# Sweep one of an edge aggregation: 4 of 16 blocks from one-hot products with the table on chip

### Which function is being tuned?

```
h = relu(layernorm(x))
agg[d] = sum over edges of edge_weight * h[src];  y = agg + eps_weight * h
y = relu(bn1(y @ w1.T)) @ w2.T * deg ** -0.5;     x = x + relu(bn2(y)) + h
h = relu(layernorm(x))
rad = silu(edge_attr_10 @ fc_w1 / sqrt(10)) * 1.679177 @ fc_w2 / 8    # one number per edge
msg = angular(h[src], edge_attr_4, four 64x64 weights) * rad
out = x + (sum of msg over the edges of each destination) / 4
```

### Which lines change?

In sweep one the blocks are taken in turns of 16. Twelve are gathered as before, now summed in pairs: the four one-hot products of two blocks write four groups of 32 output partitions of one bank, and one product with a stacked identity turns the pair and adds its halves. The other four blocks are not gathered. The table g stays in on-chip memory (49 tiles of 128 rows); each of their 16 chunks of 128 edges is turned into weights A[source, destination] for a window of 8 destinations, by one product of two one-hot matrices that VectorE makes (source modulo 128; source tile and destination, times the edge weight) and a copy by ScalarE, and 49 products of 128 by 128 with 128 by 256 multiply A with the table. The product with fc_w2 leaves TensorE: VectorE multiplies and reduces. Degrees are counted by one-column products per block and one product per four blocks. The edges of a block are laid out chunk by chunk, the attributes come in by fours of blocks, and there are 404 blocks instead of 408. Preparation makes the added index tables; the degrees no longer pass through memory before they are used. Sweep two has the same operations, in turns of 16.

```diff
-HALVES = 2
-UNROLL = HALVES * SLOTS
+MACRO = 16
+QUADS = MACRO // SLOTS
+DENSE = 4
+GATHERED = MACRO - DENSE
 REAL_SB = -(-E // SB_EDGES)
-STEPS = -(-REAL_SB // UNROLL)
-SB = STEPS * UNROLL
+SB = -(-REAL_SB // SLOTS) * SLOTS
+TURNS = SB // MACRO
+LAST_SB = SB - TURNS * MACRO
+assert LAST_SB == SLOTS and TURNS * MACRO * SB_EDGES <= E
+GROUPS = SB // SLOTS
+RUNS = TURNS * GATHERED + LAST_SB
+CHUNKS = DENSE * J
+ALL_CHUNKS = TURNS * CHUNKS
+WD = 8
...
+        self.g_res = self.big[:, 2 * NPAD:4 * NPAD].rearrange("p (t f) -> p t f", f=D)
...
+        self.sel0 = sb("sel0", [P, SLOTS, J, W])
...
+        hidden, sums = m.ps[0][:, 0:2 * P], m.ps[1][:, 0:D]
+        looked_up = [m.ps[2 + b][:, 0:NTILES * WD] for b in range(2)]
+        dense, denseT = m.ps[4][:, 0:D], m.ps[4][:, D:2 * D].rearrange("p (k n) -> p k n", k=2)
+        deg, count = m.ps[5][0:HI, 0:P], m.ps[0][:, 2 * P:2 * P + 1]
+        sumsT = [m.ps[6 + b][:, 0:4 * W].rearrange("p (k s n) -> p k s n", k=2, s=2) for b in range(2)]
+        look_ups = {u: range(3 * u - 3, 3 * u) for u in range(1, 5)} | {5: range(12, CHUNKS)}
+        products = {u: range(7 * u - 42, 7 * u - 35) for u in range(6, 13)}
+        additions = {13: range(0, 4), 14: range(4, 10), 15: range(10, CHUNKS)}
...
         @block.gpsimd
...
+                if padded(i, u) or not gathered(i, u):
                     return
...
+            def look_up(r, i, c):
+                pe.wait_ge(lookup_ready, chunk_of(r, i, c) + 1)
+                pe.wait_ge(a_sb, chunk_of(r, i, c) + 1)
+                pe.sem_inc(mark_pe, 1)
+                nc.tensor.matmul(looked_up[c % 2], m.dense_lo[:, c % 2, :], m.dense_sel[:, c % 2, :],
+                                 start=True, stop=True).then_inc(build_ready, 1)
+            def multiply(r, i, tiles):
+                if tiles[0] == 0:
+                    pe.wait_ge(a_sb, chunk_of(r, i, CHUNKS) + 2)
+                    pe.wait_ge(dense_out, r * TURNS + i + 1)
+                    pe.wait_ge(dense_added, chunk_of(r, i, 0) + 1)
+                    pe.sem_inc(mark_pe, 1)
+                for t in tiles:
+                    last = nc.tensor.matmul(dense, m.dense_a[:, t, :], m.g_res[:, t, :], start=(t == 0), stop=(t == NTILES - 1))
+                if tiles[-1] == NTILES - 1:
+                    last.then_inc(main_ready, 1)
...
+                for k in range(2):
+                    for v in (u - 1, u):
+                        for odd in range(2):
+                            j, at0 = 2 * k + odd, W * (2 * (v % 2) + odd)
+                            last = nc.tensor.matmul(sums[at0:at0 + W], m.sel0[:, v % SLOTS, j, :], m.rows[:, v % SLOTS, j, :],
+                                                    start=(k == 0), stop=(k == 1))
+                last.then_inc(sums_ready, 2)
+            def turn_pair(r, i, u):
+                run = run_of(r, i, u - 1)
+                pe.wait_ge(added, run + 1)
+                pe.wait_ge(sums_sb, pair_of(r, i, u) + 2)
+                pe.sem_inc(mark_pe, 1)
+                b = u // 2 % 2
+                for k in range(2):
+                    last = nc.tensor.matmul(sumsT[b][:, k, :, :].rearrange("p s n -> p (s n)"),
+                                            m.agg_sb0[:, b, P * k:P * (k + 1)], m.stacked[:, :], start=True, stop=True)
+                last.then_inc(sumsT_ready, 2)
+            def step(r, i, u):
+                b, q, a = u % 2, u // SLOTS, u % SLOTS
+                g = sb_of(r, i, u)
+                if a == 0:
+                    pe.wait_ge(emb_landed[q % 2], 16 * half_uses(r, i, q) + 16)
+                pe.wait_ge(hid_sb, g + SLOTS)
+                pe.sem_inc(mark_pe, 1)
+                nc.tensor.matmul(hidden, m.emb[0:J * EMB, q % 2, P * a:P * (a + 1)], m.fc1[0:J * EMB, :],
+                                 start=True, stop=True).then_inc(hid_ready, 1)
+                pe.wait_ge(sel_ready, g + 1)
+                pe.sem_inc(mark_pe, 1)
+                pair = gathered(i, u) and u % 2 == 1
+                if pair:
+                    sum_pair(r, i, u)
+                if not last_turn(i):
+                    for c in look_ups.get(u, ()):
+                        look_up(r, i, c)
+                    if u in products:
+                        multiply(r, i, products[u])
+                pe.wait_ge(hid_sb, g + SLOTS + 1)
+                pe.sem_inc(mark_pe, 1)
+                for j in range(J):
+                    last = nc.tensor.matmul(count[W * a:W * (a + 1)], m.maskb[:, b, j, :], m.ones_b[:, 0:1],
+                                            start=(j == 0), stop=(j == J - 1))
+                last.then_inc(count_ready, 1)
+                if pair:
+                    turn_pair(r, i, u)
+                if u == 13 and not last_turn(i):
+                    turn_dense(r, i)
+                if a == SLOTS - 1:
+                    pe.wait_ge(deg_sel, r * GROUPS + i * QUADS + q + 2)
+                    pe.sem_inc(mark_pe, 1)
+                    nc.tensor.matmul(deg, m.deg_hiw[:, :], m.deg_lo[:, :], start=False, stop=False).then_inc(deg_done, 1)
...
+            def step(r, i, u):
+                b, run = u % 2, run_of(r, i, u - 1)
+                act.wait_ge(hid_ready, sb_of(r, i, u) + 1)
+                act.wait_ge(rad_sb, sb_of(r, i, u) + 1)
+                act.sem_inc(mark_a, 1)
+                nc.scalar.activation(m.hid[:, b, :], hidden, ACT.Silu, scale=EMB ** -0.5).then_inc(hid_sb, 1)
+                if gathered(i, u) and u % 2 == 1:
+                    act.wait_ge(sums_ready, run + 2 + SLOTS)
+                    act.sem_inc(mark_a, 1)
+                    nc.scalar.activation(m.agg_sb0[:, u // 2 % 2, :], sums, ACT.Copy).then_inc(sums_sb, 1)
+                if last_turn(i):
+                    return
+                for c in look_ups.get(u, ()):
+                    act.wait_ge(build_ready, chunk_of(r, i, c) + 3)
+                    act.sem_inc(mark_a, 1)
+                    nc.scalar.activation(m.dense_a[:, :, WD * c:WD * (c + 1)],
+                                         looked_up[c % 2].rearrange("p (t n) -> p t n", n=WD), ACT.Copy).then_inc(a_sb, 1)
+                if u == 12:
+                    act.wait_ge(main_ready, r * TURNS + i + 1)
+                    act.sem_inc(mark_a, 1)
+                    nc.scalar.activation(m.dense_sb, dense, ACT.Copy).then_inc(dense_out, 1)
...
+            def look_up(r, i, c):
+                dve.wait_ge(build_ready, chunk_of(r, i, c) + 1)
+                dve.sem_inc(mark_d, 1)
+                nc.vector.tensor_scalar(m.dense_lo[:, c % 2, :], m.iota_p[:, :], m.cols[:, 0, c:c + 1], None, ALU.is_equal)
+                nc.vector.tensor_scalar(m.dense_sel[:, c % 2, :], m.iota_d[:, :], m.cols[:, 1, c:c + 1], m.cols[:, 2, c:c + 1],
+                                        ALU.is_equal, ALU.mult).then_inc(lookup_ready, 1)
...
+            def degrees(r, i, q):
+                group = r * GROUPS + i * QUADS + q
+                dve.wait_ge(deg_done, group + 1)
+                dve.sem_inc(mark_d, 1)
+                nc.vector.tensor_scalar(m.deg_lo[:, :], m.iota_p[:, :], m.window_at[:, 1, q:q + 1], None, ALU.is_equal)
+                nc.vector.tensor_scalar(m.deg_hi[:, :], m.iota_p[:, 0:HI], m.window_at[:, 0, q:q + 1], None,
+                                        ALU.is_equal).then_inc(deg_hot, 1)
+                dve.wait_ge(deg_hot, group + 1)
+                dve.wait_ge(count_ready, sb_of(r, i, SLOTS * q + SLOTS - 1) + 2)
+                nc.vector.tensor_tensor(m.deg_hiw[:, :], m.deg_hi[:, :], count.to_broadcast([P, HI]),
+                                        ALU.mult).then_inc(deg_sel, 1)
...
+                if not last_turn(i):
+                    for c in look_ups.get(u, ()):
+                        look_up(r, i, c)
+                dve.wait_ge(count_ready, g + 1)
+                dve.sem_inc(mark_d, 1)
+                select(t + 1, 1 - b, (u + 1) % SLOTS, g + 1, gathered(i, (u + 1) % MACRO))
+                if a == SLOTS - 1:
+                    degrees(r, i, q)
+                if a == 0:
+                    dve.wait_ge(attr_landed[q % 2], 16 * half_uses(r, i, q) + 16)
+                dve.wait_ge(hid_sb, g + 1 + SLOTS)
+                hid = m.hid[:, b, :].rearrange("p (j k) -> p j k", j=J)
+                nc.vector.tensor_tensor(hid, hid, m.fc2[:, :].unsqueeze(1).to_broadcast([P, J, HID]), ALU.mult).then_inc(weighed, 1)
+                dve.wait_ge(weighed, g + 1)
+                nc.vector.tensor_reduce(m.radial[:, b, :], hid, AX.X, ALU.add).then_inc(rad_ready, 1)
+                dve.wait_ge(rad_ready, g + 1)
+                dve.sem_inc(mark_d, 1)
+                nc.vector.tensor_tensor(m.coef[:, bass.ds(t, 1), :, :].rearrange("p t j c -> p (t j) c"),
+                                        m.attr[:, q % 2, 4 * J * a:4 * J * (a + 1)].rearrange("p (j c) -> p j c", j=J),
+                                        m.radial[:, b, :].unsqueeze(2).to_broadcast([P, J, 4]), ALU.mult).then_inc(rad_sb, 1)
```

(160 more changed lines are left out.)

533 lines of the change are left out of this document (339 added, 194 removed).

### Where does the old version spend its time?

One profiled execution on the slowest core, in us unless ns is written; L12 is line 12 of the kernel. 1 busy time (PEld: TensorE's weight loads), 2 busy tenths in 40 slices (PEclk: granted clock), 3 DMA queues, 4 the chain that ended last, 5 costly groups with the idle time before them and its releaser, 6 DMA issues. The chain is left out here.

```text
span 4412.7 us, 60377 instructions
## 1 busy us (share of the span) xinstructions
PE 3342.2 (76%) x14986; PEld 2130.1 (48%) x14986; DVE 1179.3 (27%) x3804; ACT 716.1 (16%) x1969; POOL 3143.2 (71%) x3274
## 2 busy tenths in 40 slices
PE   6888888888888888888746666666666666666668
PEld 5454454544444444545424444444444444444447
DVE  6122122212122122212462222222222222222223
ACT  5111111111111111111250000000000000000000
POOL 3777777777777777777237777777777777777771
PEclk9778778778788777877868888888887878788789
DMA  7333333333333333333443333333333333333335
GB/s 242 108 109 110 109 110 109 109 109 109 109 109 109 110 109 110 109 110 109 130 138 104 105 104 105 104 105 104 105 104 105 104 104 105 103 105 105 104 104 146
DMA packets 246354, 496.01 MB, mean 112 GB/s; under 512 B 86095, under 2 KB 137185, under 8 KB 246201
## 3 DMA queue, kind: packets, MB, share of 16 engines
q0 software_dynamic: 154752, 422.78, 32.3%
q1 hardware_dynamic: 84942, 66.54, 5.1%
q10 hardware_dynamic: 6636, 6.40, 0.4%
HBM read 462.83 MB, written 32.67 MB: 112 GB/s over the span
## 5 line engine op out<-in xcount | busy, mean ns | idle before, releaser
L581 POOL DMA_INDIRECT rows<-h_tab,idx x1612 | 1543.8, 958 | 496.7 <-issue 434.6
L581 POOL DMA_INDIRECT rows<-g_tab,idx x1612 | 1529.5, 949 | 493.4 <-issue 422.4
L611 PE MATMUL bank<-rows,sel 128*128 128x256 f32 x3264 | 1105.1, 498 | 409.6 <-DMA rows<-h_tab,idx 402.7
L611 PE MATMUL bank<-rows,big 128*32 128x256 f32 x3264 | 1084.7, 493 | 261.4 <-DMA rows<-g_tab,idx 220.7
L611 PEld LDWEIGHTS bank<-rows,sel 128*128 128x128 f32 x3264 | 776.5, 249 | 628.6 <-issue 493.9
L611 PEld LDWEIGHTS bank<-rows,big 128*32 128x32 f32 x3264 | 409.5, 136 | 753.5 <-issue 605.2
L637 PE MATMUL bank<-ident,agg_sb 128*128 128x128 f32 x1632 | 277.9, 297 | 277.5 <-ACT agg_sb L657 277.5
L637 PEld LDWEIGHTS bank<-ident,agg_sb 128*128 128x128 f32 x1632 | 185.0, 149 | 475.0 <-issue 475.0
L699 DVE TENSOR_TENSOR coef<-big,bank 128x16 f32 x408 | 69.8, 171 | 1250.1 <-PE bank L618 1250.1
L656 ACT ACTIVATE agg_sb<-bank 128x64 f32<-128x64 f32 x408 | 91.0, 223 | 1856.1 <-PE bank L611 1856.1
L710 DVE TENSOR_TENSOR big<-big,bank 128x32 f32 x408 | 76.8, 188 | 1173.1 <-PE bank L637 1173.1
(11 more groups left out here) (99 smaller groups left out, 1419.2 us busy)
## 6 DMA issues: line engine op xcount, KB each, us to landing
rows<-g_tab,idx POOLq DMA_INDIRECT x1612
rows<-h_tab,idx POOLq DMA_INDIRECT x1612, 2.7
big<-in_emb_rows SPq DMA_DIRECT2D x102, 80.0 KB
xh_tab<-rows SPq DMA_DIRECT2D x25, 256.0 KB, 2.2
g_tab<-rows SPq DMA_DIRECT2D x25, 256.0 KB, 2.5
big<-xh_tab SPq DMA_DIRECT2D x5, 1280.0 KB, 13.9
x_tab<-rows SPq DMA_DIRECT2D x25, 256.0 KB, 2.1
h_tab<-rows SPq DMA_DIRECT2D x25, 256.0 KB, 2.2
```

The lines of the kernel that those rows point to most:

```text
L581: pool.indirect_dma_start(out=m.rows[:, a, j, :], out_offset=None, in_=table, in_offset=bass.IndirectOffsetOnAxis(ap=m.idx[:, h, J * a + j ...
L611: last = nc.tensor.matmul(sums[b], sel, m.rows[:, a, j, :], start=(j == 0), stop=(j == J - 1))
```

### How long did it take before?

| | |
|---|---|
| median time | 4421.18 us |
| profiled execution | 4414.49 us, span 4412.7 us |
| TensorE (PE) busy | 3342.2 us (76%) |
| GpSimd (POOL) busy | 3143.2 us (71%) |
| VectorE (DVE) busy | 1179.3 us (27%) |
| ScalarE (ACT) busy | 716.1 us (16%) |
| gathers of sweep one (L581, g_tab) | 1612, busy 1529.5 us, idle before them 493.4 us |
| gathers of sweep two (L581, h_tab) | 1612, busy 1543.8 us, idle before them 496.7 us |

### What did the forecast say?

GpSimd's gather issue (80.2 us a turn) bounds the kernel; the bottleneck passes to TensorE (67 us) or near balance. At 65 us a turn, 25 x (80.2 - 65) = 380 us less: 4040 us, range 3940 to 4210.

### Faster or slower?

Slower: a run takes 5.1% more time than it did.

The changed kernel takes 4643.51 us (median of four runs, 4640.62 to 4650.68) against 4420.78 us for the kernel before in its four: a ratio of 1.0507 (1.0489 to 1.0525), 223 us slower. A turn of sixteen blocks was to take 65 us and takes 88.7 us (80.2 us before).

A forecast was written before the change was run, and what follows sets the result against it.

The forecast's parts named there:

- GpSimd needs 60.2 us a turn: Sweep one, GpSimd's gather issue: with four of sixteen gathers dropped, a turn of sixteen blocks needs 48 x 1.254 = 60.2 us.
- TensorE has 67 us of work a turn, so 65 us with some overlap: Sweep one, TensorE: sums, dense product, look-ups, radial layer, counts and turning take 67 us at the faster clock; 65 taken.
- VectorE stays under 50 us a turn: Sweep one, VectorE: it gains about 20 us a turn by the sizes of its operations and stays under 50 us.
- The strongest way to the other side: TensorE, ScalarE, VectorE chain: waits hold the clock at 0.80 without overlap, 84 us a turn, 4515 us; slower given 0.08.
- Sweep two and the rest stay within 10 us: Outside sweep one: the time of sweep two and the rest of the kernel was to stay within 10 us.

### Why was the prediction wrong?

It forecast 4040 us (3940 to 4210) and the kernel took 4643.5 us, 5.1% slower than before. The step that failed took a turn for as long as the engine with the most work, 65 us, and put VectorE off the path because its busy time stays under 50 us; the turn took 88.7 us.

**The main cause.** The positions of the windows that VectorE adds to, 28 a turn of sixteen blocks, are loaded into its registers in front of the additions, in program order, and the next mask, one-hot matrix and radial product stand behind them. With the windows at fixed places, and nothing else changed, the kernel took 4297.9 us, 2.7% faster than the kernel before, while the changed kernel was 5.1% slower: the 345 us between them are more than the whole loss of 223 us. They hold three things that this cut takes out together: the loads and address arithmetic (gaps of 0.7 to 1.7 us), slightly longer additions (1.09 instead of 0.79 us for four), and a fetch of VectorE's program at the turn of the loop (2.84 against 0.34 us). The last is told from the others: with the radial product left out the loads stayed, the instruction packets fell from 140 to 20 and the wait went too. Of the 13.6 us a turn that fixed windows gave, the fetch is then about 2.5 and the shorter additions about 2; some 9 us a turn, 230 us in 25 turns, are left for the loads, with the higher clock that TensorE had without them (an estimate from these numbers).

**"GpSimd needs 60.2 us a turn".** Right as work: 48 gathers are left, busy 46.9 us and some 0.3 us between them. But it worked in 46.9 of 88.7 us. With four blocks of slots it runs ahead by four blocks at most, and then waits, 19.6 us in one piece, until TensorE sums the next pair.

**"TensorE has 67 us of work a turn, so 65 us with some overlap".** The busy time came to 67.4 us by luck, as errors cancel. The gathered sums took 8.2 us a turn and not 22.7: a pair, priced at 3.78 us, took 1.07 us at the faster clock, since products for four groups of 32 output partitions ran together. Against that the look-ups took 16.9 us and not 10.8 (a half, priced at 0.34 us, took 0.40 at its fastest and 0.60 at the lower clock), the radial layer 12.7 and not 7.6, and counts and turning some 10 and not 3; the dense product took 23.2, as priced. The Trainium skill (TensorE: Matmul & The Clock Gate, Part 3) says that products in different column groups run together, and the trace agrees: 16 halves in 1.07 us, against 8 in 1.89 us for one group. TensorE's work is a floor and not the cause: with the radial product, the loads and the one-hot matrices all taken from VectorE, the kernel took 4147.3 us, and in one turn of it, 68.5 us long, TensorE was busy for 62.5. The whole turn of 88.7 us was 20 us above that, with the same work on TensorE.

**"VectorE stays under 50 us a turn".** It did, with 42.4 us busy (it gained 26.5 us, not 20), and this is the step that failed: busy time was taken for all that the engine does. The waits in front of its additions (1.7 us for a pair, 0.16 with fixed windows; 0.7, 0.9 and 1.5 us for the dense ones) are no busy time, and the busy time that there is does not spread over the turn. In the look-up steps (35 us) and the last steps (20 us) VectorE, TensorE and ScalarE pass results to one another, while in the steps with the products (34 us) TensorE is full. The turn is the sum of three stretches with different limits and not the largest sum over one engine. With 47 of the 49 products left out, some 22 us of TensorE's work a turn, the kernel still took 4462.9 us, and the look-up steps 35.6 us; the steps with the products then went at GpSimd's pace, 26.5 us.

**The radial product on VectorE and the sums in pairs** are not what slows by themselves. With the radial product left out the kernel took 4547.9 us, 3.4 us a turn less, of which the program fetch explains about 2.5; the look-up steps took 36.9 us instead of 35.0, as the granted clock in them fell from 0.80 to 0.69. With all sixteen blocks gathered, and pairs and radial product kept, it took 4453.0 us, 0.7% over the kernel before, at GpSimd's pace. The one-hot matrices of the look-ups do count: without them, and without VectorE's wait for the look-up before, 4464.6 us. The single savings (96, 345 and 179 us) add to 620, in which the program fetch, some 63 us, stands twice; together they gave 496, and TensorE was then full in the look-up steps and the steps with the products, 57.0 of 57.3 us.

**The strongest way to the other side** was named as a chain between three engines that holds the clock at 0.80, 84 us a turn and 4515 us. The chain was right; it was given a chance of 0.08. The clock is 1.00 where products come one behind the other, 0.80 in the look-up steps and 0.58 in the last ones. It rose to 0.87 and 0.65 there when the loads went, so in part it is a consequence of the waits. But it has a price of its own: in the look-up steps 2.7 of the 6.3 us that went with the loads are time that TensorE was busy less, and without the radial product it fell to 0.69 there, which is not explained. And the 84 us were 67 us of work stretched by the clock, while TensorE was busy in 67.4 of the 88.7 us and waited in the rest.

**"Sweep two and the rest stay within 10 us".** They did not: preparation took 16.6 us more in the profiled executions and sweep two 28.2. Sweep two's gathers took 975 ns each instead of 958; with other cuts of sweep one they took 964 to 968, and why is open.

### What carries over to other kernels?

Sum an engine's queue and not its busy time: register loads, address arithmetic and the branch of a long loop are not counted as busy, and they cost nothing while the engine waits anyway and everything once it is on the path. Before work is moved to an engine with 27% busy time, lay out one turn step by step and ask in each stretch which engine the others wait for; with few buffer slots, stretches with different limits add up (argued from the waits: no run changed the number of slots or the order of the steps). In the code the loads for a pair stand behind the wait for its turned sums; loading them before that wait is the obvious next change, and no run shows what it gives. A cut that leaves such loads out, at fixed addresses, is cheap and tells what they cost, once the program fetch that it also changes is taken off.

### What did the runs show that was not expected?

Products for four groups of 32 output partitions ran together: 16 halves of 256 columns in 1.07 us.

A long loop body fetched part of its program in every turn: 140 instruction packets (1.15 MB) against 19 with fixed windows, and 2.84 us against 0.34 at the loop's branch. The Trainium skill (Runtime: NRT & Kernel Launch, Instruction fetch mechanics) says that a taken branch to a target outside the instruction memory's current window waits for a DMA; the packets and the wait agree, and no run here shows the size of that window.

With less work TensorE was slower per product: with all sixteen blocks gathered its granted clock was 0.50 from 300 to 1100 us of sweep one, the lower level throughout, and it didn't lengthen the turn, as GpSimd set the pace. In the changed kernel without the radial product a lower clock had its price: the look-up steps, at 0.69 instead of 0.80, took 1.9 us longer.
